# A dynamic convolution and an int8 convolution: two chunks convolved together with 64x32 and 32x32 tiles, and full-array matmuls in the second

## The chip, the cores and the metric

One core of one Trainium2 chip. The metric is device time of one execution in microseconds; the kernel before takes 4310.03 us, the median of three runs (4309.67 to 4334.14).

## The reference

Two layers on x of shape (16, 16, 512, 512), fp32. Each normalizes its input over groups of two channels and adds a 3x3 convolution of it to the input. The first one's kernels are mixed per image from three experts, with weights from the pooled input; the second convolves integers of 8 bits.

```python
# layer 0: _gn over groups of 2 channels, then
pooled = x.mean(axis=(2, 3))
routing = jax.nn.softmax(pooled @ fc_w.T + fc_b, axis=1)
kernels = jnp.einsum('bn,noihw->boihw', routing, w_experts)
xp = jnp.pad(x, ((0, 0), (0, 0), (1, 1), (1, 1)), mode='reflect')
out = conv(xp, kernels) + bias            # one kernel set per image
# layer 1: _gn again, then
scale_input = jnp.max(jnp.abs(x)) / 128.0 # over the whole batch
x_q = jnp.round(jnp.clip(x / scale_input, -127, 127))
out = conv(x_q, weight_int8) * (scale_input * scale_weight) + bias   # zero padding
# both: x = x + layer(_gn(x))
```

## The kernel before

An image is cut into 16 chunks (KC) of 32 rows. A chunk lies in SBUF as 128 partitions (four quadrants of 32: two rows by 16 channels) by four places (G) of 514 columns. So a quadrant and a place name a pair of rows, and neighbouring pairs lie in neighbouring quadrants. 256 chunks (N) make the batch.

**Stage 1** runs over the images. The residual and the normalization are folded into the weights w32, which DVE and PE work out for the next image while the present one is convolved (`statistics`, `late_means`, `variance`, `logits`, `routing` on DVE, small matmuls at L453 to L466 on PE). For chunk k PE runs `tops` (L415) and `bottoms` (L430), each 48 fp32 matmuls of 32x32 tiles and 512 columns, into the half k % 2 of the PSUM tile `acc` (each half is four banks). Between them stands a wait for all of tops (L495), because two row groups of the array may not add into one bank at a time. ACT moves the half to y[k % 2] (L356) and squares it (L361), DVE takes the maximum (L655), and SP stores y to `mid` in HBM with one DMA of 1 MB (L239). ACT may write y[k % 2] again once the store of chunk k - 2 has landed (L354). SP's queue also loads x: when chunk k is convolved, its slot gets a chunk of the next image (L226 to L232), in order, ahead of the store of chunk k.

**The bridge** joins the maxima and variances of all images to one scale.

**Stage 2** runs over the chunks of `mid`. SP loads a chunk seven ahead (L259), ACT scales it to y (L392), DVE makes integers of it (L763, L765), bf16, in q16. PE runs `conv1` (L520): four phases of 36 matmuls of 32x32 tiles, each bf16 with 512 columns, with a wait for the phase before (L541), since the tiles of one phase never share a bank across row groups. DVE adds the result to the chunk in two halves (L778), SP stores it (L253). DVE's order for chunk n is: first half of L778, the integers of chunk n + 3, second half. PE may start chunk n when DVE has done n - 2 (L523).

Of the kernel before, what the change touches and what calls it, by code (L numbers as in the profile page):

```python
# [17 lines left out]
LEAD = 4  # L18
LEAD1 = 3
# [6 lines left out]
TAPS1 = 9 * T  # L26
# [9 lines left out]
def conv_preact_pair(nc, x, ends, w_experts, fc, columns, w_int8, consts, out):  # L36
# [6 lines left out]
    mid = nc.dram_tensor("mid", [N, P, CW], f32).ap()  # L43

    with ExitStack() as ctx:
# [10 lines left out]

        xs = sb("xs", [P, SLOTS, G * WP])

        ends_x = sb("ends_x", [T, 2, 2, WP])
# [7 lines left out]
        w_ints = sb("w_ints", [P, TAPS1])  # L67
# [79 lines left out]
        tops_done = sem("tops_done")  # L147
# [32 lines left out]
        phase_done = sem("phase_done")  # L180
# [12 lines left out]
        with nc.Block() as block:  # L193

            @block.sync
            def _(sp):
                for to, of in ((w_ints[:], w_int8), (cst[:], consts), (fcw[:], fc), (cols[:], columns)):
                    sp.dma_start(to, of).then_inc(consts_in, 16)
# [12 lines left out]
                for u in range(2):  # L211
                    sp.sem_inc(mid_out[u], 16)
# [7 lines left out]

                def image(b, odd, left):
                    for k in range(KC):
                        n = b * KC + k

                        if left > 1 or (left == 1 and k < KC - LEAD):
                            sp.wait_ge(conv_done, 16 * n + 16)  # L226
                            if k < KC - LEAD:
                                load_x(b + 1, k + LEAD, 1 - odd)
                            else:
                                load_x(b + 2, k - (KC - LEAD), odd)  # L230
                                if k == KC - 1:
                                    load_ends(b + 2, odd)  # L232
                        elif left == 0:
                            if k < 2:
                                sp.wait_ge(mid_out[k], 16 * (KC // 2 + 1))
                            sp.wait_ge(conv_done, 16 * n + 16)
                            sp.dma_start(xs[:, k, 0:CW], mid[k]).then_inc(first_in, 16)
                        sp.wait_ge(y_done, n + (1 + AHEAD))
                        sp.dma_start(mid[n], y[:, k % 2, :]).then_inc(mid_out[k % 2], 16)  # L239
# [7 lines left out]
                for u in range(2):  # L247
                    sp.wait_ge(mid_out[u], 16 * (N // 2 + 1))

                def step1(b, j, u, loads):  # L250
# [3 lines left out]
                    if loads:  # L254
# [5 lines left out]
                                     mid[b * KC + j * RING + (u + AHEAD1)]).then_inc(mid_in[(u + AHEAD1) % RING], 16)  # L260
# [90 lines left out]
            def _(act):  # L351
                def evacuate(b, k, odd):
                    n = b * KC + k
                    act.wait_ge(mid_out[k % 2], 16 * (b * (KC // 2) + (k // 2 + 1)))  # L354
                    act.wait_ge(conv_done, 16 * n + 16)
# [39 lines left out]
                for u in range(2):  # L395
                    act.wait_ge(mid_out[u], 16 * (N // 2 + 1))
# [10 lines left out]
            def _(pe):  # L407
# [7 lines left out]
                def tops(k, odd):  # L415

                    for dx in range(3):
                        for a in range(G):
                            for r in range(G):
                                if k == 0 and a == 0 and r == 0:  # L420
                                    rows = ends_x[:, odd, 0, :]
                                else:
                                    rows = rows_of(k, odd)[quadrant(r), a, :]
                                at = (k % 2 * G + r) * W
                                made = nc.tensor.matmul(acc[quadrant((a + r) % G), at:at + W], w32[quadrant(r), odd, dx * T:(dx + 1) * T],  # L425
                                                        rows[:, dx:dx + W], start=(dx == 0), stop=False)
                                if dx == 2:
                                    made.then_inc(tops_done, 1)
# [91 lines left out]
                def conv1(b, j, u, first, last):  # L520
# [7 lines left out]
                    def cell(r, bank, phase, tap, col, place, chunk, ends_phase):  # L528
# [6 lines left out]
                        if ends_phase:  # L535
                            made.then_inc(phase_done, 1)
# [363 lines left out]
```

## Time and profile before

| | us |
|---|---|
| median of three runs | 4310.03 |
| profiled execution | 4343.2 |
| its span, first to last instruction | 4341.4 |
| PE busy | 3154.5 (73%) |
| DVE busy | 2566.3 (59%) |
| ACT busy | 1580.4 (36%) |
| DMA moved | 1089 MB, mean 251 GB/s |
| mean granted TensorE clock | 0.878 of 2.4 GHz |

Busy time of PE counts overlapping matmuls once; with small tiles up to 16 run at a time, so a busy PE need not be a full one. PEld is the weight load that goes ahead of each matmul. An fp32 matmul shows as two of each. "Idle before" is the time that an engine stood still ahead of a group, and "issue" means that nothing in the kernel released it.

### The profile page before, as it was taken

The numbers are of one execution on the slowest core, as the hardware profiler recorded it, in microseconds if no ns is written. First come the engines' busy times: TensorE is split into PE (matmuls) and PEld (weight loads), VectorE is DVE, ScalarE is ACT, GpSimd is POOL, SyncE is SP. The second block draws the span as 40 slices with busy tenths as digits, with TensorE's granted clock in tenths as the row PEclk, the third lists the DMA queues.
The fourth block names the chain that finished last, engine by engine and source line by source line (L and its number), as shares of the span: only waits on it lengthen the run. The fifth ranks groups of instructions, "written<-read, shape, count | busy, mean of one in ns | idle before, by whom it ended". The sixth has DMA issues, their size and how long they took to land.

```text
span 4341.4 us, 189249 instructions
## 1 busy us (share of the span) xinstructions
PE 3154.5 (73%) x86342; PEld 1536.1 (35%) x86342; DVE 2566.3 (59%) x2775; ACT 1580.4 (36%) x1057; POOL 133.5 (3%) x438
## 2 busy tenths in 40 slices
PE   3888988888888898898995565666555665555555
PEld 2444444444444444444452222222222222222222
DVE  7655655656556565565525565676456566655655
ACT  1444444444444444444543222232222222222221
POOL 0000000000000000000000000000000000000000
PEclk9999999999999999999997777787677777777777
DMA  7666666666666666676663676877567787767766
GB/s 289 250 237 243 249 237 244 248 235 249 245 231 243 220 254 254 229 260 240 233 257 139 247 280 242 310 296 266 215 255 271 262 305 274 261 242 267 272 247 239
DMA packets 149676, 1089.24 MB, mean 251 GB/s; under 512 B 16977, under 2 KB 17105, under 8 KB 17873
## 3 DMA queue, kind: packets, MB, share of 16 engines
q1 hardware_dynamic: 148944, 1077.89, 66.9%
q8 instruction: 655, 10.73, 1.0%
q14 instruction: 77, 0.62, 0.0%
HBM read 540.95 MB, written 536.87 MB: 248 GB/s over the span
## 4 chain that ended last, share of the span: by engine, by line
issue 54%; PE 38%; DVE 5%; POOL 3%; DMA 1%; DVEq 0%; POOLq 0%; ACT 0%; SPq 0%; ACTq 0%
PE acc L532 29%; PE acc L425 4%; PE acc L445 4%; DVE xs L778 2%; DVE y L763 2%; POOL rstd L290 1%; POOL diff L285 1%; DMA xs<-in_x 1%; DVE bn L581 1%; DVE xs L765 0%; POOLq L283 0%; DVEq L784 0%; POOL masked L304 0%; DVEq L778 0%; DVE w L635 0%
## 5 line engine op out<-in xcount | busy, mean ns | idle before, releaser
L532 PE MATMUL acc<-xs,w 32*32 32x512 bf16 x36768 | 1193.3, 474 | 829.7 <-issue 435.0
L425 PE MATMUL acc<-xs,w 32*32 32x512 f32 x24480 | 1091.6, 608 | 95.4 <-issue 94.9
L778 DVE SCALAR_TENSOR_TENSOR xs<-acc,out_scale,xs 128x1024 f32 (+1 forms) x512 | 654.8, 1281 | 775.4 <-PE acc L532 774.5
L445 PE MATMUL acc<-xs,w 32*32 32x512 f32 x24480 | 975.4, 601 | 156.7 <-issue 102.6
L392 ACT ACTIVATE y<-xs,q_bias,q_scale 128x2048 f32 x256 | 536.1, 2094 | 1474.6 <-DVE xs L765 1399.3
L532 PEld LDWEIGHTS acc<-xs,w 32*32 32x32 bf16 x36768 | 524.5, 96 | 1498.3 <-issue 1427.2
L655 DVE TENSOR_REDUCE maxs<-squared 128x2048 f32 (+1 forms) x256 | 584.6, 2284 | 736.2 <-ACT squared L361 731.3
L356 ACT ACTIVATE y<-acc,y_bias 128x2048 f32<-128x2048 f32 x256 | 503.4, 1966 | 1092.0 <-PE acc L445 1092.0
L425 PEld LDWEIGHTS acc<-xs,w 32*32 32x32 f32 x24480 | 592.6, 104 | 440.1 <-issue 287.4
L581 DVE BATCH_NORM_STATS2 bn<-xs 128x6 f32<-128x512 f32 x1024 | 629.8, 679 | 34.0 <-DMA xs<-in_x 30.5
L445 PEld LDWEIGHTS acc<-xs,w 32*32 32x32 f32 x24480 | 388.6, 103 | 700.2 <-issue 622.1
L361 ACT ACTIVATE squared<-y,minus_mean 128x2048 f32<-128x2048 f32 x256 | 512.6, 2002 | 31.7 <-ACT y L356 6.0
L765 DVE TENSOR_SCALAR xs<-y 128x2048 bf16<-128x2048 f32 x256 | 314.7, 1229 | 8.7
L763 DVE TENSOR_SCALAR y<-y 128x2048 f32<-128x2048 f32 x256 | 311.6, 1217 | 2.5 <-ACT y L392 2.5
L285 POOL TENSOR_TENSOR diff<-xs 128x8 f32<-128x8 f32 x256 | 51.7, 202 | 1856.0 <-DVE bn L581 1856.0
L425 PE MATMUL acc<-ends_x,w 32*32 32x512 f32 x96 | 60.8, 752 | 23.8 <-issue 16.7
L608 DVE COPY gs<-acc 128x50 f32<-128x50 f32 x16 | 3.4, 211 | 95.6 <-PE acc L454 95.6
L290 POOL TENSOR_TENSOR rstd<-var,minus_half 128x17 f32<-128x17 f32 x16 | 48.9, 3059 | 172.9 <-DVE var L610 172.9
L366 ACT ACTIVATE expo<-logit 128x3 f32<-128x3 f32 x16 | 3.3, 204 | 131.2 <-DVE logit L626 131.2
L445 PE MATMUL acc<-ends_x,w 32*32 32x512 f32 x96 | 49.9, 599 | 0.0
L361 ACT ACTIVATION_READ_ACCUMULATOR squared<-y,minus_mean (+1 forms) x256 | 47.7, 186 | 0.0
L532 PE MATMUL acc<-no_row,w 32*32 32x512 bf16 x96 | 45.3, 604 | 0.0
(85 smaller groups left out, 262.7 us busy)
## 6 DMA issues: line engine op xcount, KB each, us to landing
xs<-in_x SPq DMA_DIRECT2D x256, 1028.0 KB, 5.7
mid<-y SPq DMA_DIRECT2D x256, 1024.0 KB, 7.1
xs<-mid SPq DMA_DIRECT2D x256, 1024.0 KB, 7.8
out<-xs SPq DMA_DIRECT2D x256, 1024.0 KB, 5.0
ends_x<-in_ends SPq DMA_DIRECT2D x16, 128.5 KB, 5.8
cst<-in_consts SPq DMA_DIRECT2D x1, 440.0 KB, 3.0
we<-in_w_experts SPq DMA_DIRECT2D x1, 288.0 KB, 11.5
w_ints<-in_w_int SPq DMA_DIRECT2D x1, 144.0 KB, 2.2
```

The costliest lines, as they stand in the source:

```text
L285: nc.gpsimd.tensor_tensor(diff[:, odd, i * G:(i + 1) * G, :], rows[:, :, 0:2], rows[:, :, W:W + 2], ALU.subtract).then_inc(diff_done, 1)
L356: nc.scalar.activation(y[:, k % 2, :], acc[:, k % 2 * CW:(k % 2 + 1) * CW], ACT.Identity, bias=y_bias[:, odd:odd + 1]).then_inc(y_done, 1)
L361: nc.scalar.activation(squared[:, k % 2, :], y[:, k % 2, :], ACT.Square, bias=minus_mean[:, bass.ds(b, 1)], accum_out=squares[:, bass.ds(n ...
L392: nc.scalar.activation(y[:, u % 2, :], xs[:, j * RING + u, 0:CW], ACT.Identity, scale=q_scale[:, bass.ds(b, 1)], bias=q_bias[:, bass.ds(b, ...
L425: made = nc.tensor.matmul(acc[quadrant((a + r) % G), at:at + W], w32[quadrant(r), odd, dx * T:(dx + 1) * T], rows[:, dx:dx + W], start=(dx ...
L445: made = nc.tensor.matmul(acc[quadrant((a + bank) % G), at:at + W], w32[quadrant(r), odd, (3 + dx) * T:(4 + dx) * T], rows[:, dx:dx + W], ...
L532: made = nc.tensor.matmul(acc[quadrant(col), at:at + W], w8[quadrant(r), tap * T:(tap + 1) * T], for_rows[:, tap % 3:tap % 3 + W], start=( ...
L581: last = nc.vector.bn_stats(bn[:, odd, i * G + a, :], rows[:, a, 1:W + 1])
L655: nc.vector.tensor_reduce(out=maxs[:, bass.ds(n, 1)], in_=squared[:, k % 2, :], axis=AX, op=ALU.max).then_inc(range_done, 1)
L763: nc.vector.tensor_scalar(y[:, u % 2, :], y[:, u % 2, :], QMAX, ROUND, ALU.min, ALU.add).then_inc(clipped_done, 1)
L765: nc.vector.tensor_scalar(q16[:, u * G:(u + 1) * G, 1:W + 1], y[:, u % 2, :].rearrange("p (b w) -> p b w", b=G), ROUND - QMAX, ROUND, ALU. ...
L778: nc.vector.scalar_tensor_tensor(out=kept, in0=made, scalar=out_scale[:], in1=kept, op0=ALU.mult, op1=ALU.add).then_inc(out_done, 1)
```

## The change

In stage 1 two chunks are convolved together. Image rows are taken in pairs. The pairs at an even place need four input rows that all lie in one half of the partitions, so one 64x32 tile does what took two 32x32 ones (`evens`); they fill the first half of acc. The pairs at an odd place need rows of both halves, and keep 32x32 tiles, in two steps with a wait between them (`odds`); they fill the second half of acc. So y's two halves now hold even and odd pairs of two chunks, no longer one chunk each. The store puts them into the chunks' order in `mid`: eight DMAs of 32 partitions for each half. In that order each place of a chunk holds four pairs that follow each other across all 128 partitions, so stage 2 can use the whole array: 12 matmuls of 128x128, then 12 of 32x32 for the pair above and 12 for the pair below, with one wait between these. SP frees both chunks of a pair at once and issues: eight stores of the even half, the load of the first chunk, eight stores of the odd half, the load of the second. The stage-2 weights grow from 9 x 32 to 1728 columns and are loaded into `squared`, which is free at the start.

```diff
...
-TAPS1 = 9 * T
+TAPS1 = 3 * G * P + 6 * T
+EDGE = 3 * G * P
...
-    mid = nc.dram_tensor("mid", [N, P, CW], f32).ap()
+
+    mid = nc.dram_tensor("mid", [N, P * CW], f32).ap()
+    mid_chunks = mid.rearrange("n (p w) -> n p w", p=P)
+    mid_pairs = mid.rearrange("(d h) (p w) -> d h p w", h=2, p=P)
...
-        w_ints = sb("w_ints", [P, TAPS1])
+        w_ints = squared[:, 0, 0:TAPS1]
...
+                def store(b, d, e):
+
+                    sp.wait_ge(y_done, b * KC + (2 * d + e + 1 + AHEAD))
+                    for i in range(2):
+                        for to in range(G):
+                            a = (to - 2 * i - e) % G
+                            rows = slice(to * T, (to + 1) * T)
+                            sp.dma_start(mid_pairs[b * (KC // 2) + d, :, rows, a * W:(a + 1) * W].rearrange("h r w -> r h w"),
+                                         y[rows, e, 2 * i * W:(2 * i + 2) * W].rearrange("r (h w) -> r h w", h=2)).then_inc(mid_out[e], 16)
+
                 def image(b, odd, left):
...
-                        sp.wait_ge(y_done, n + (1 + AHEAD))
-                        sp.dma_start(mid[n], y[:, k % 2, :]).then_inc(mid_out[k % 2], 16)
+                    for d in range(KC // 2):
+                        store(b, d, 0)
+
+                        for c in (2 * d, 2 * d + 1):
+                            if c % 2 == 0:
+                                sp.wait_ge(conv_done, 12 * KC * b + 24 * (d + 1))
+                            if left > 1 or (left == 1 and c < KC - LEAD):
+                                if c < KC - LEAD:
+                                    load_x(b + 1, c + LEAD, 1 - odd)
...
+                            if c % 2 == 0:
+                                store(b, d, 1)
...
-                    act.wait_ge(mid_out[k % 2], 16 * (b * (KC // 2) + (k // 2 + 1)))
-                    act.wait_ge(conv_done, 16 * n + 16)
+                    act.wait_ge(mid_out[k % 2], SENT * (b * (KC // 2) + (k // 2 + 1)))
+                    act.wait_ge(conv_done, 12 * n + (12 if k % 2 else 8))
...
+                def evens(d, odd, h):
 
                     for dx in range(3):
...
+                        for q in range(G):
+                            for i in range(2):
+                                half = slice(2 * i * T, 2 * (i + 1) * T)
+                                if d == 0 and h == 0 and q == 0 and i == 0:
+                                    rows = ends_x[half, odd, 0, :]
                                 else:
...
+                                    rows = rows_of(2 * d + h, odd)[half, q, :]
+                                at = (2 * i + h) * W
+                                made = nc.tensor.matmul(acc[quadrant((2 * i + q) % G), at:at + W], w32[half, odd, dx * T:(dx + 1) * T],
+                                                        rows[:, dx:dx + W], start=(dx == 0), stop=(dx == 2))
+                                if h == 1 and dx == 2:
+                                    made.then_inc(conv_done, 1)
+
+                def odds(d, odd, second):
+
 
                     for dx in range(3):
...
+                        for q in range(G):
+                            for i in range(2):
+                                for lower in range(2):
+                                    h = lower ^ second
+                                    r = (2 * i + 1 + lower) % G
+                                    c, place = 2 * d + h, q
+                                    if r == 0:
+                                        c, place = (c, q + 1) if q < G - 1 else (c + 1, 0)
+                                    rows = rows_of(c, odd)[quadrant(r), place, :] if c < KC else ends_x[quadrant(0), odd, 1, :]
+                                    at = (G + 2 * i + h) * W
+                                    made = nc.tensor.matmul(acc[quadrant((2 * i + 1 + q) % G), at:at + W],
+                                                            w32[quadrant(r), odd, (3 + dx) * T:(4 + dx) * T], rows[:, dx:dx + W],
+                                                            start=(second == 0 and dx == 0), stop=(second == 1 and dx == 2))
+                                    if dx == 2:
+                                        made.then_inc(conv_done if second else firsts_done, 1)
...
-                        tops(k, odd)
+                        if k % 2 == 0:
+                            evens(k // 2, odd, 0)
+                        else:
+                            odds(k // 2, odd, 0)
...
-                        pe.wait_ge(tops_done, 16 * n + 16)
-                        settled()
-                        bottoms(k, odd)
+                        if k % 2 == 0:
+                            evens(k // 2, odd, 1)
+                        else:
+
+                            pe.wait_ge(firsts_done, 8 * n + 8)
+                            settled()
+                            odds(k // 2, odd, 1)
...
+                    for a in range(G):
+                        for dx in range(3):
+                            nc.tensor.matmul(acc[:, at(a)], w8[:, (3 * a + dx) * P:(3 * a + dx + 1) * P], far(a)[:, dx:dx + W],
+                                             start=(dx == 0), stop=(dx == 2))
+                    for dx in range(3):
+                        for a in range(G):
+                            r, to = quadrant((a + 2) % G), quadrant(a)
+                            made = nc.tensor.matmul(acc[to, at(a)], w8[r, EDGE + dx * T:EDGE + (dx + 1) * T], far(a - 1)[r, dx:dx + W],
+                                                    start=False, stop=(dx == 2), skip_group_check=True)
+                            if dx == 2:
+                                made.then_inc(above_done, 1)
+
+                    pe.wait_ge(above_done, G * n + G)
                     settled()
...
+                    for dx in range(3):
+                        for a in range(G):
+                            r, to = quadrant((a + 1) % G), quadrant((a + 3) % G)
+                            made = nc.tensor.matmul(acc[to, at(a)], w8[r, EDGE + (3 + dx) * T:EDGE + (4 + dx) * T], far(a + 1)[r, dx:dx + W],
+                                                    start=False, stop=(dx == 2), skip_group_check=True)
+                            if dx == 2:
+                                made.then_inc(below_done, 1)
...
```

## Rows read from the trace of the kernel before

**Rows 1.** Windows: two stages; then PE, PEld, DVE, ACT, POOL, clock, DMA share, GB/s.
```profile
62.00:2296.00 2234.00, 1957.49 (x49456) 1008.65 (x49437) 1275.12 (x1637) 1038.84 (x796) 119.56 (x405) 0.99 0.66 242
...
2320.00:4341.00 2021.00, 1193.25 (x36864) 524.39 (x36864) 1232.97 (x1020) 529.86 (x253) 0.00 (x0) 0.76 0.70 259
```

**Rows 2.** Timeline of DVE, stage 2: start, us, operation, count, idle before.
```profile
3011.03 1.28 DVE L778 SCALAR_TENSOR_TENSOR xs<-acc,out_scale,xs 128x1024 f32 x1 [0.71 <-PE acc L532]
...
3014.62 2.55 DVE L778 SCALAR_TENSOR_TENSOR xs<-acc,out_scale,xs 128x1024 f32 x2
```

**Rows 3.** Timeline of PE, stage 2, full clock and then half clock.
```profile
3023.75 0.86 PE L532 MATMUL acc<-xs,w 32*32 32x512 bf16 x36 [0.47 <-PE acc L532]
...
3033.32 0.59 PE L532 MATMUL acc<-xs,w 32*32 32x512 bf16 x13 [2.99 <-issue]
3034.24 2.69 PE L532 MATMUL acc<-xs,w 32*32 32x512 bf16 x72 [0.33 <-PE acc L532]
3037.36 1.05 PE L532 MATMUL acc<-xs,w 32*32 32x512 bf16 x36 [0.43 <-PE acc L532]
3038.89 0.39 PE L532 MATMUL acc<-xs,w 32*32 32x512 bf16 x3 [0.49 <-PE acc L532]
3041.61 1.49 PE L532 MATMUL acc<-xs,w 32*32 32x512 bf16 x33 [2.32 <-issue]
...
3121.77 1.50 PE L532 MATMUL acc<-xs,w 32*32 32x512 bf16 x36 [0.47 <-PE acc L532]
```

**Rows 4.** DMA, instruction queue: packets, MB; 500 to 1500 us, then 3000 to 3500 us.
```profile
q8 instruction: 179, 2.93, 1.1%
...
q8 instruction: 62, 1.02, 0.9%
```

**Rows 5.** Windows of stage 2 without stops, with stops, and one of full DMA load.
```profile
3000.00:3025.00 25.00, 16.41 (x696) 8.64 (x684) 22.82 (x19) 8.38 (x4) 0.00 (x0) 0.99 0.82 320
3025.00:3075.00 50.00, 26.36 (x672) 10.57 (x682) 22.84 (x20) 10.47 (x5) 0.00 (x0) 0.63 0.65 236
3012.00:3025.00 13.00, 8.47 (x360) 4.31 (x351) 12.18 (x11) 4.19 (x2) 0.00 (x0) 1.00 1.01 402
```

**Rows 6.** Timeline of PE, stage 1: the bottoms of two chunks in a row.
```profile
1521.50 3.67 PE L445 MATMUL acc<-xs,w 32*32 32x512 f32 x95 [0.29 <-PE acc L425]
...
1528.84 3.40 PE L445 MATMUL acc<-xs,w 32*32 32x512 f32 x96 [0.20 <-PE acc L425]
```

**Rows 7.** Timeline of PE at the change of image, stage 2.
```profile
3061.81 1.46 PE L532 MATMUL acc<-xs,w 32*32 32x512 bf16 x27 [6.42 <-issue]
3065.98 0.63 PE L532 MATMUL acc<-xs,w 32*32 32x512 bf16 x9 [2.71 <-issue]
```

**Rows 8.** Timeline of PE's weight loads: after a wait, in a stream, at another shape.
```profile
1528.81 0.56 PEld L445 LDWEIGHTS acc<-xs,w 32*32 32x32 f32 x33 [1.08 <-issue]
...
1530.57 0.77 PEld L445 LDWEIGHTS acc<-xs,w 32*32 32x32 f32 x31 [0.21 <-issue]
...
1605.38 0.30 PEld L453 LDWEIGHTS acc<-spread,cst 128*128 128x128 f32 x2 [0.84 <-issue]
```

**Rows 9.** Timeline of SP's queue, stage 1: the issue of a store.
```profile
1534.73 0.36 SPq L239 DMA_DIRECT2D mid<-y  x1
```

**Rows 10.** Windows of the start: loads of x, then we, then ends_x.
```profile
10.00:50.00 40.00, 0.00 (x0) 0.00 (x0) 39.26 (x64) 0.00 (x0) 3.02 (x15) 1.00 1.02 409
...
45.00:45.50 0.50, 0.00 (x0) 0.00 (x0) 0.47 (x2) 0.00 (x0) 0.00 (x0) 1.00 1.05 410
...
46.50:47.00 0.50, 0.00 (x0) 0.00 (x0) 0.50 (x2) 0.00 (x0) 0.00 (x0) 1.00 1.18 207
```

**Rows 11.** Page, groups of instructions: the evacuation; busy us, mean ns, idle, releaser.
```profile
L356 ACT ACTIVATE y<-acc,y_bias 128x2048 f32<-128x2048 f32 x256 | 503.4, 1966 | 1092.0 <-PE acc L445 1092.0
```

**Rows 12.** Page, DMA issues: count, KB each, median us to landing.
```profile
mid<-y SPq DMA_DIRECT2D x256, 1024.0 KB, 7.1
...
w_ints<-in_w_int SPq DMA_DIRECT2D x1, 144.0 KB, 2.2
```

More of the change, by code:

```diff
@@ L18 @@
 LEAD = 4
+SENT = 8 * 16
 LEAD1 = 3
@@ L512, in _, with at @@
                 nc.tensor.matmul(small_odd[:, 2 * P:2 * P + 1], ones_row[:], peak0[:], start=True, stop=True).then_inc(groups_ready, 1)
-                def opens(cell_bank, col, phase):
-                    rows = {0: (0, 1, 2), G - 1: (0, -1, 2)}.get(cell_bank, (-1, 0, 1))
-                    phases = [(cell_bank - col - d) % G for d in rows]
-                    return phase == min(phases), phase == max(phases)
                 def conv1(b, j, u, first, last):
                     n = b * KC + j * RING + u
-                    half = u % 2 * G
+                    def at(place):
+                        return slice((u % 2 * G + place) * W, (u % 2 * G + place + 1) * W)
@@ L803, in _taps, with _shifts @@
     return weights.reshape(kernels.shape[:-4] + (T, T))
-def _sets(kernels, row_pairs):
+def _shifts(kernels, rows):
     import numpy as np
-    sets = [_taps(kernels, rows, (0, 1), shift) for rows in row_pairs for shift in range(3)]
-    return np.concatenate([np.concatenate(sets, axis=-1)] * G, axis=-2)
+    return np.concatenate([_taps(kernels, rows, (0, 1), shift) for shift in range(3)], axis=-1)
 def _first_conv(kernels):
-    return _sets(kernels, ((-1, 0), (1, 2)))
+    import numpy as np
+    upper, lower = _shifts(kernels, (-1, 0)), _shifts(kernels, (1, 2))
+    return np.concatenate([np.concatenate([upper, lower], axis=-1), np.concatenate([lower, upper], axis=-1)] * 2, axis=-2)
 def _second_conv(kernels):
-    return _sets(kernels, ((0, 1), (-2, -1), (2, 3)))
+    import numpy as np
+    own, above, below = (_shifts(kernels, rows) for rows in ((0, 1), (-2, -1), (2, 3)))
+    weights = np.zeros((G, T, TAPS1), kernels.dtype)
+    for a in range(G):
+        for dx in range(3):
+            for into in range(G):
+                for step, tile in ((0, own), (-1, above), (1, below)):
+                    if 0 <= into + step < G:
+                        first = (3 * a + dx) * P + (into + a) % G * T
+                        weights[(into + step + a) % G, :, first:first + T] = tile[:, dx * T:(dx + 1) * T]
+    weights[:, :, EDGE:EDGE + 3 * T] = above
+    weights[:, :, EDGE + 3 * T:] = below
+    return weights.reshape(P, TAPS1)
 def _wide(a):
@@ L841, in _image @@
     a = a.reshape(B, KC, G, 2, C, G, W)
-    pairs = [a[:, :, (i + j) % G, :, :, j, :] for i in range(G) for j in range(G)]
+    pairs = [a[:, :, (j + i) % G, :, :, i, :] for i in range(G) for j in range(G)]
     return np.ascontiguousarray(np.stack(pairs, axis=2).transpose(0, 4, 1, 2, 3, 5)).reshape(B, C, H, W)
```

116 lines of the change are left out of this document (30 added, 86 removed).

## The prediction

> **What bounds the kernel now.** I read the stages first, then the groups of instructions, then single stretches. The windows [rows 1] cut the 4341.4 us span into a start (62 us), stage 1, the first convolution (2234 us), a bridge (24 us) and stage 2, the second convolution (2021 us). Per chunk, of 256, that is 8.73 us and 7.89 us. In neither stage is an arithmetic engine full: PE is busy for 88% of stage 1 and 59% of stage 2, DVE for 57% and 61%, the DMA engines for 66% and 70%. So the reader has to ask what makes PE late.
>
> In stage 2 DVE needs 4.87 us a chunk: it starts one at 3011.03 us and the next, the second L778 of the pair that starts at 3014.62, 1.28 us after that. Ahead of a chunk it waits for L532, here 0.71 us [rows 2]. PE works in phases of 36 matmuls on 12 tiles. A phase takes 0.86 us and a wait of 0.47 us at the full clock, 1.50 and 0.47 us at half of it [rows 3]; four phases are 5.3 or 7.9 us. But phases are also cut in the middle by idle stretches of 2.3 to 3.0 us that nothing in the kernel explains ("issue"), and one of them ends at about every 124th matmul: in [rows 3], 13 + 72 + 36 + 3 = 124 lie between the stops at 3033.32 and 3041.61. The DMA table shows what that is: 62 instruction packets of 16 KB in 500 us [rows 4], one in 8.1 us, so about 256 instructions (a matmul and its weight load are two) for each packet. PE runs out of instructions. The stops also take the clock down: it is 0.99 in 3000 to 3025 us, which has no stop, and 0.63 in the next 50 us, which has several [rows 5].
>
> Stage 1 has the same disease, milder. An fp32 matmul is two records, so a chunk has 192 pairs of weight load and matmul, and 179 packets come in 1000 us [rows 4]: 1.55 for each chunk. An undisturbed chunk takes 7.34 us, from 1521.50 to 1528.84 [rows 6]; the mean is 8.73. The clock is 0.99 there throughout [rows 1].
>
> **The change, stage 2.** 144 tile matmuls in four phases become 12 of 128x128 and 2 x 12 of 32x32, with one semaphore wait between the last two groups. The instructions fall from 288 to 72 a chunk, so a packet lasts 3.6 chunks instead of one: the fetch stops inside a chunk go.
>
> PE's new time has no row of its own, so I build it. A phase puts three matmuls on each tile; halving the clock adds 1.50 - 0.86 = 0.64 us, that is three times 0.213 us. So a 512-column bf16 matmul costs 0.213 us at full clock and 0.427 us at half, and a group has 0.22 us of its own. Then a chunk is (2.56 + 0.22) for the 12 full ones, 1.33 for the first edge group with its wait and 0.86 for the second: 4.97 us; at half clock 5.12 + 0.22 + 1.97 + 1.50 = 8.81 us. That a full-array matmul streams like a tile's is my choice; the other end is that they don't overlap at all, 12 x 0.39 us (three alone, at 3038.89 in [rows 3]) in the place of 2.56, 7.1 us a chunk.
>
> DMA is not changed here: 2.10 MB a chunk. At full load the queues moved 402 GB/s with a share of 1.01 [rows 5], so 5.22 us. With DVE at 4.87, PE at 4.97 and DMA at 5.22, DMA becomes the bound by a little. PE holds only two halves of PSUM, so engines this close will disturb each other; I take 5.5 us, 1408 us for 256. PE also stops where its loops jump: 6.42 us and 2.71 us around an image's end [rows 7]. Half of the sum is covered by the chunk ahead: 16 x 4.6 = 73 us. Stage 2: 1481 us, 540 less. If DVE, DMA and PE mesh perfectly and nothing stops it is 256 x 5.22 = 1336; with full matmuls that don't overlap, 256 x 7.1 = 1818.
>
> **The change, stage 1.** Tile time stays: for two chunks there were 192 matmuls on 16 tiles, 12 on each; now there are 48 on eight tiles of 64x32 (6 each) and 96 on 16 tiles (6 each). Again 12 on each. The instructions fall from 768 to 576 for two chunks, a quarter of the packets: 0.39 less a chunk. The whole of 8.73 - 7.34 = 1.39 us set against 1.55 packets gives 0.90 us for one, so 0.35 us a chunk, 90 us saved. That is the upper price, since part of the 1.39 us is the chain between images; if it were all chain nothing is saved.
>
> Drains: before, two chunks have two semaphore waits (tops to bottoms), where weight loading stands still for 1.08 us against 0.21 us inside a stream [rows 8]: 0.85 us each. After, one such wait is left (odds, first to second), but PE now changes tile shape twice, from 32x32 to 64x32 and back. A change of shape is in the trace at L453, where a 128x128 weight load waits 0.84 us [rows 8]: 0.6 us over the stream. So 1.7 us become 0.85 + 1.2 = 2.05 us for two chunks, +45 us in all. The ends are no cost for a change of shape (-109 us) and 0.84 us in full (+106 us). The Trainium skill says in TensorEngine Tiling (Array Packing), Key Properties, that a change of tiling mode drains TensorE while changing tile does not; by it the two changes are charged as I do, and without it stage 1 would be 154 us shorter than I say.
>
> Stores: one DMA of 1 MB with 8 KB pieces becomes eight of 128 KB with 2 KB pieces, each from 32 partitions. SP issues one in 0.36 us [rows 9], so 2.9 us a chunk instead of 0.36, on a queue that has one load beside it in 8.7 us; hidden. What waits behind them: the load of the second chunk of a pair now stands behind eight stores and ACT's second evacuation, some 5 us later than before; it is wanted more than ten chunks later, except the last of an image, for whose statistics L453 waits once an image. I give that nothing; the full 5 us would be 80 us. The moved bytes are the same, but their rate is not. Small pieces cost little: the load of we, in 2.3 KB pieces, ran at 410 GB/s [rows 10]. The two loads of ends_x, 32 partitions each, came behind it and moved 207 GB/s with the share at 1.18. So 32 partitions get half the rate. If the stores do too, they take 1.05 MB / 0.207 = 5.1 us, and with a load at 409 GB/s (2.6 us) DMA needs 7.7 us a chunk; if stores from different partitions overlap, 5.2 us. 7.7 is under 8.7: no new bound, but the queues are 88% busy and instruction packets wait in them. I add 0.1 us a chunk, 26 us.
>
> y is safe: its evacuation, eight issues and landing are about 2 + 2.9 + 7 us [rows 11, 12], and a half is wanted again after two chunks, 17 us.
>
> Stage 1: 2234 - 90 + 45 + 26 = 2215 us. The start gets a larger w_ints (0.74 MB more at 409 GB/s, 2 us): 64 us. The bridge stays at 24.
>
> **Sum.** 64 + 2215 + 24 + 1481 = 3784 us against a span of 4341.4. The profiled execution took 4343.2 us, the median of the runs is 4310.03, a ratio of 0.992. So 3755 us.
>
> **The rivals.**
> - Stage 1 gains in earnest (0.10): shape changes and fetches both at the cheap end, 7.6 us a chunk, 1946 us; 3490 us. For it: fewer instructions in the same tile time. Against: two of three drains are new.
> - Stage 1 gets bound by DMA (0.12): the half-rate stores fill the queues (7.7 us), the stops of 1.39 us and the later loads come on top, to 9.6 us a chunk, 2458 us; 4000 us. For it: [rows 10]. Against: eight stores take turns on all partitions.
> - Stage 2's clock alternates (0.10): PE now waits for DMA, and stops took the clock down before [rows 5]. Half of the chunks at 8.81 us: 256 x 7.15 + 73 = 1904 us; 4175 us. Against: the gaps that come from waiting are 0.3 to 0.5 us, those that brought it down were 2 us and more.
> - Slower: stage 2 never leaves the half clock (0.05): 256 x 8.81 + 73 = 2328 us; 4600 us. It decides from 7.9 us a chunk on. Against: in [rows 5] it returned when the phases ran without a stop.
> - Slower: the eight stores run one after another (0.03). A lone load of 144 KB takes 2.2 us to land [rows 12]; eight of these are 17.6 us a chunk, 4506 us for stage 1; 6030 us. Against: the two of ends_x in a row moved 207 GB/s, 0.63 us for 128 KB, so the wait for landing overlaps. The Trainium skill, DMA: Bandwidth & Descriptors, Bandwidth, has as a rule to batch to 1 MiB or more, since small transfers pay mostly their fixed cost; by that rule the change is a loss unless, as the trace has it, fixed costs overlap.
>
> **How the numbers follow.** The forecast has 0.60, its own range 3640 to 3880. The other cases are above. The range 3490 to 4080 leaves out the alternating clock, both slow cases and half of the case in which stage 1 gains, 0.2 in all. Under 1% can't be told from no change here. Slower 0.08, within 1% 0.02 (the alternating clock at its worst), faster 0.90.
>
> **What would show it.** Stage 2 at 5.2 to 5.8 us a chunk, DMA share above 0.9, PE clock above 0.9 and nearly no "issue" idle at L532's successors; about 17 instruction packets in 500 us where there are 62. Stage 1 at 8.4 to 8.9 us a chunk, with weight-load gaps of about 0.8 us at both changes of shape, about 15% fewer stops, and DMA share at 0.85 or more though the GB/s stay at 240. I am wrong if stage 1 falls below 8 us (then drains or fetches were priced wrongly), if its DMA share stays at 0.66 (stores don't run at half rate), or if the clock in stage 2 is below 0.9.

## The result and the profile after

| | before | after |
|---|---|---|
| median of four runs, us | 4319.84 (4309.67 to 4334.14) | 3407.82 (3391.26 to 3418.25) |
| span of the profiled execution, us | 4341.4 | 3410.1 |
| stage 1, us (a chunk) | 2234 (8.73) | 1947 (7.61) |
| bridge, us | 24 | 24 |
| stage 2, us (a chunk) | 2021 (7.89) | 1376 (5.37) |

The ratio is 0.788, with a 95% interval of 0.784 to 0.793. The direction was forecast, but the time lies below the range (3490 to 4080). Against my sum of 3784 us the span is 374 us shorter: 268 in stage 1 (2215 forecast), 105 in stage 2 (1481 forecast) and 1 in the start.

Windows of the changed kernel: stage 1 and stage 2, with the columns of [rows 1].
```profile
63.00:2010.40 1947.40, 1720.96 (x37168) 669.85 (x37168) 1267.91 (x1637) 1039.42 (x795) 120.02 (x405) 0.96 0.87 277
...
2034.40:3410.10 1375.70, 1146.91 (x9216) 408.65 (x9216) 1235.17 (x1020) 530.34 (x253) 0.00 (x0) 0.97 0.96 378
```
Both stages now use the DMA engines much more, at 0.87 and 0.96. In stage 2 the granted clock went from 0.76 to 0.97, and PE runs 9216 matmuls in the place of 36864. DVE is busy for 90% of that stage. In stage 1 the clock went the other way, from 0.99 to 0.96.

PE at the start of stage 2, to be read against [rows 3]: a chunk at half clock, then chunks at full clock.
```profile
2034.43 5.30 PE L559 MATMUL acc<-xs,w 128*128 128x512 bf16 x12 [8.68 <-DVE xs L786]
...
2046.85 2.77 PE L559 MATMUL acc<-xs,w 128*128 128x512 bf16 x12 [0.70 <-DVE xs L799]
2049.55 0.83 PE L564 MATMUL acc<-xs,w 32*32 32x512 bf16 x12
...
2051.63 2.77 PE L559 MATMUL acc<-xs,w 128*128 128x512 bf16 x12 [0.18 <-DVE xs L799]
```
The prices that had no row of their own were right: the 12 full matmuls take 2.77 us (2.78 built) and 5.30 us at half clock (5.34 built). Here PE waits for DVE, and a chunk follows after 4.8 us (2051.63 - 2046.85), near the 4.87 us that DVE needs. From 2041 us on PE has no idle stretch at "issue" in stage 2: all its idle time of note is behind DVE (L799) or its own edge matmuls (L564).

The DMA table in 500 to 1500 us and in 2400 to 2900 us, against [rows 4].
```profile
q8 instruction: 156, 2.56, 1.0%
...
q1 hardware_dynamic: 26442, 192.60, 99.0%
...
q8 instruction: 1, 0.02, 0.0%
```
In stage 2 one instruction packet came in 500 us, where there had been 62 and I had expected 17. PE has twelve chunks written out in its loop over the images, 12 x 72 = 864 matmuls and weight loads where there had been 12 x 288 = 3456. In these 500 us it goes through that loop more than five times on one packet. So its instructions aren't fetched again, and its jumps show no stop. The queues are 99% full and move 385 GB/s. Stage 1 fetches 156 packets with 131 loads of a chunk, 1.19 for a chunk; I had counted 1.55 - 0.39 = 1.16.

PE in stage 1, one undisturbed pair of chunks: evens, odds first, odds second, and the next evens; then the wait at an image's end, the 48 records behind it, and 48 records a little later.
```profile
1362.08 5.42 PE L446 MATMUL acc<-xs,w 64*32 64x512 f32 x96
1367.43 3.40 PE L465 MATMUL acc<-xs,w 32*32 32x512 f32 x96
1371.32 3.40 PE L465 MATMUL acc<-xs,w 32*32 32x512 f32 x96 [0.48 <-PE acc L465]
1374.65 5.40 PE L446 MATMUL acc<-xs,w 64*32 64x512 f32 x96
...
1398.61 0.66 PE L473 MATMUL acc<-spread,cst 128*128 128x48 f32 x2 [7.28 <-DVE spread L625]
...
1399.56 5.37 PE L446 MATMUL acc<-xs,w 64*32 64x512 f32 x48
...
1415.38 2.81 PE L446 MATMUL acc<-xs,w 64*32 64x512 f32 x48
```
A pair takes 12.57 us (1374.65 - 1362.08), 6.3 a chunk, and no stop cuts it. That is below even the 7.34 us that I had called undisturbed. Behind the wait of 7.28 us at an image's end the clock is at 1.2 GHz (0.50 in 1399.5 to 1404.5 us), and 48 records of the evens take 5.37 us in the place of 2.81. In the trace the clock stands at 1.2 GHz for 137 us of stage 1, before the change for 55.

The waits of the changed kernel: total us, times, longest. PE's idle time at "issue" is where the stops show.
```profile
ACT y L412 <- DMA xs<-mid: 735.5, 225, 4.6
DVE bn L602 <- DMA xs<-in_x: 521.1, 199, 7.8
...
PE acc L559 <- DVE xs L799: 159.6, 233, 2.0
ACT y L376 <- DMA mid<-y: 140.0, 51, 5.4
...
PE acc L473 <- DVE spread L625: 113.7, 16, 53.0
...
PE acc L446 <- issue: 65.5, 36, 5.0
...
PE acc L465 <- issue: 37.8, 39, 2.3
```
The same waits of the kernel before:
```profile
PE acc L425 <- issue: 111.7, 115, 4.4
PE acc L445 <- issue: 102.6, 93, 2.2
...
PE acc L453 <- DVE spread L604: 51.8, 1, 51.8
...
DVE bn L581 <- DMA xs<-in_x: 30.5, 31, 2.9
```
In stage 2 ACT waits for loads. In stage 1 there are two waits that I had priced at nothing. DVE's statistics wait 521 us for x (L602, before L581) and pass some of it on to L473 (before L453): one of L473's waits, 53.0 us, lies in the start, as the 51.8 us before, so stage 1 has 61 us in 15 waits where it had none. And ACT waits 140 us until the stores have freed y. PE's idle time at "issue" in stage 1 fell from 214 us in 208 waits to 103 us in 75.

The page's DMA issues, and SP's queue in stage 1, against [rows 9] and [rows 12].
```profile
mid<-y SPq DMA_DIRECT2D x2048, 128.0 KB, 4.3
```
```profile
1499.71 4.52 SPq L237 DMA_DIRECT2D mid<-y  x8
1504.48 0.92 SPq L213 DMA_DIRECT2D xs<-in_x  x1
1506.24 5.21 SPq L237 DMA_DIRECT2D mid<-y  x8
...
1512.82 6.18 SPq L237 DMA_DIRECT2D mid<-y  x8
```
Eight stores take SP 4.5 to 6.2 us here, not 8 x 0.36 = 2.9.

### The profile page after: what moved, and what is told of

It reads as the page before. It is cut to its first block, busy times and chain, and to the rows that moved or that the text cites. A ratio compares the mean times of both kernels' runs of the same rounds, so it can differ in the third digit from the quotient of the medians.

```text
span 3410.1 us, 112690 instructions
## 1 busy us (share of the span) xinstructions
PE 2871.4 (84%) x46406; PEld 1081.3 (32%) x46406; DVE 2561.9 (75%) x2775; ACT 1581.6 (46%) x1057; POOL 134.0 (4%) x438
## 4 chain that ended last, share of the span: by engine, by line
issue 49%; DMA 18%; PE 16%; DVE 9%; POOL 3%; ACT 3%; SPq 1%; DVEq 0%; POOLq 0%; ACTq 0%
DMA xs<-mid 16%; PE acc L559 5%; PE acc L465 5%; DVE xs L799 4%; PE acc L446 4%; DVE y L784 3%; ACT y L412 2%; PE acc L574 1%; PE acc L564 1%; POOL rstd L310 1%; DMA xs<-in_x 1%; POOL diff L305 1%; DVE bn L602 1%; SPq L273 1%; SPq L237 0%
## 5 line engine op out<-in xcount | busy, mean ns | idle before, releaser
L602 DVE BATCH_NORM_STATS2 bn<-xs 128x6 f32<-128x512 f32 x1024 | 631.3, 681 | 522.5 <-DMA xs<-in_x 521.1
L465 PE MATMUL acc<-xs,w 32*32 32x512 f32 x24480 | 925.5, 600 | 94.1 <-PE acc L465 51.4
L559 PE MATMUL acc<-xs,w 128*128 128x512 bf16 x3072 | 741.7, 392 | 168.5 <-DVE xs L799 159.6
L446 PE MATMUL acc<-xs,w 64*32 64x512 f32 x12192 | 785.5, 624 | 39.8 <-issue 39.4
L799 DVE SCALAR_TENSOR_TENSOR xs<-acc,out_scale,xs 128x1024 f32 (+1 forms) x512 | 641.5, 1279 | 45.3 <-PE acc L574 42.8
L465 PEld LDWEIGHTS acc<-xs,w 32*32 32x32 f32 x24480 | 396.7, 103 | 607.1 <-issue 537.4
L559 PEld LDWEIGHTS acc<-xs,w 128*128 128x128 bf16 x3072 | 285.7, 100 | 622.3 <-issue 308.7
L446 PEld LDWEIGHTS acc<-xs,w 64*32 64x32 f32 x12192 | 244.0, 110 | 500.2 <-issue 497.5
L574 PE MATMUL acc<-xs,w 32*32 32x512 bf16 x3024 | 212.5, 376 | 61.8 <-PE acc L564 61.8
L564 PE MATMUL acc<-xs,w 32*32 32x512 bf16 x3024 | 211.9, 378 | 0.0
L574 PEld LDWEIGHTS acc<-xs,w 32*32 32x32 bf16 x3024 | 67.0, 90 | 207.4 <-issue 181.3
L473 PE MATMUL acc<-spread,cst 128*128 128x48 f32 x32 | 9.1, 377 | 113.7 <-DVE spread L625 113.7
L564 PEld LDWEIGHTS acc<-xs,w 32*32 32x32 bf16 x3024 | 55.8, 90 | 129.4 <-issue 102.2
L446 PE MATMUL acc<-ends_x,w 64*32 64x512 f32 x96 | 54.4, 709 | 27.1 <-issue 26.0
```

The costliest lines, as they stand in the source:

```text
L446: made = nc.tensor.matmul(acc[quadrant((2 * i + q) % G), at:at + W], w32[half, odd, dx * T:(dx + 1) * T], rows[:, dx:dx + W], start=(dx == ...
L465: made = nc.tensor.matmul(acc[quadrant((2 * i + 1 + q) % G), at:at + W], w32[quadrant(r), odd, (3 + dx) * T:(4 + dx) * T], rows[:, dx:dx + W],
L559: nc.tensor.matmul(acc[:, at(a)], w8[:, (3 * a + dx) * P:(3 * a + dx + 1) * P], far(a)[:, dx:dx + W], start=(dx == 0), stop=(dx == 2))
L574: made = nc.tensor.matmul(acc[to, at(a)], w8[r, EDGE + (3 + dx) * T:EDGE + (4 + dx) * T], far(a + 1)[r, dx:dx + W], start=False, stop=(dx ...
L602: last = nc.vector.bn_stats(bn[:, odd, i * G + a, :], rows[:, a, 1:W + 1])
L799: nc.vector.scalar_tensor_tensor(out=kept, in0=made, scalar=out_scale[:], in1=kept, op0=ALU.mult, op1=ALU.add).then_inc(out_done, 1)
```

## The experiments

Stage 1 is cut the same way in all runs, from 63 us to 3.5 us ahead of the bridge's square root on POOL: 2237 us before, 1951 us after. Where no interval stands, the time is that of one run; the four runs of the changed kernel lie up to 27 us apart.

**The second conv's bound.** From the second image on, stage 2 loads half of each line of columns from mid, so its input is incomplete:
```
-    sp.dma_start(xs[:, ..., 0:CW],
-                 mid_chunks[b * KC + j * RING + (u + AHEAD1)]) ...
+    sp.dma_start(xs[:, ..., 0:HALF],
+                 mid_chunks[b * KC + j * RING + (u + AHEAD1), :, 0:HALF]) ...
```


> The changed kernel with stage 2's loads from mid cut to half of their columns (old data in the rest), from the second image on. Theory A (DMA is what bounds stage 2 now, at 5.37 us a chunk and a share of 0.96): stage 2 falls from 1376 us to DVE's 4.9 us a chunk, 1250 to 1290 us, with a share near 0.8 and ACT's 735 us of waiting for xs<-mid gone. Theory B (DVE and PE in turns are the bound and DMA only fills up): stage 2 stays within 1350 to 1380 us.

3315.03 us. The window of its stage 2, one of its waits, and a window of the changed kernel:
```profile
2047.00:3313.20 1266.20, 1116.05 (x9216) 399.79 (x9215) 1225.09 (x1020) 529.92 (x253) 0.00 (x0) 1.00 0.90 311
```
```profile
ACT y L412 <- DVE xs L786: 712.4, 254, 5.4
```
```profile
2434.00:2634.00 200.00, 161.59 (x1337) 57.97 (x1334) 181.30 (x151) 77.55 (x37) 0.00 (x0) 1.00 1.00 390
```
Stage 2 falls from 1376 to 1266 us, 4.95 a chunk, and ACT no longer waits for DMA. The clock (0.97 there, 1.00 here) isn't what did it: in the last window the changed kernel has 1.00 too and still takes 5.4 us a chunk (1337 matmuls of 36 a chunk in 200 us). So DMA bounds it, by 0.4 us a chunk, and DVE is next: it is busy for 1225 of the 1266 us.

**Stage 1 with its DMA load taken off.** Three kernels load, but for the first image and four chunks of the second, only 256 columns of each chunk of x, so their x is incomplete: the kernel before (where c is called k), the changed one, and the changed one with the 64x32 tiles undone (the even row pairs by 32x32 tiles in two steps, as the odd ones).
```
-    sp.dma_start(xs[:, slot_of(c, odd), :], x[b, c]) ...
+    sp.dma_start(xs[:, slot_of(c, odd), 0:cols], x[b, c, :, 0:cols]) ...
...
-    load_x(b + 1, c + LEAD, 1 - odd)
+    load_x(b + 1, c + LEAD, 1 - odd, 256)
```


> The kernel before with the loads of x inside the loop of stage 1 cut to 256 of 2056 columns, the rest of the slot keeping old data (same work of the engines, other values). The DMA share of stage 1 falls from 0.66 to about 0.38. Theory A (PE's stops are instruction packets that come late because the DMA queues are full of data): the stops shrink and stage 1 falls from 2234 us to 1850 to 2050 us. Theory B (a packet takes its time whatever the queues carry; only how fast PE uses instructions up matters): stage 1 stays within 2180 to 2240 us.

> The changed kernel with the loads of x inside the loop of stage 1 cut to 256 of 2056 columns (old data in the rest), as e10_before_small_load does it to the kernel before, which then had no stops in stage 1 and took 1914 us for it, 7.0 us a chunk. What is left between the two is PE's own time. Theory A (PE itself is faster by the 64x32 tiles, 12.5 us for an undisturbed pair against 14.0): stage 1 at 1700 to 1780 us, 150 to 200 us less than 1914. Theory B (the step of the prediction: two changes of tile shape cost more than the wait that went): stage 1 at 1910 to 1960 us.

> e2_evens_32 (pairs of chunks, even pairs in 32x32 tiles in two steps) with the same short loads. Theory A (the 64x32 tiles make PE's gain, working on two chunks at once makes none): stage 1 within 25 us of the 1914 us of e10_before_small_load. Theory B (pairing the chunks saves PE time by itself): 1850 us or less.

3992.75, 3180.51 and 3339.89 us. Windows of stage 1 of the three, in that order:
```profile
63.00:1976.60 1913.60, 1825.71 (x49456) 1093.61 (x49424) 1270.88 (x1637) 1042.64 (x798) 119.56 (x405) 0.99 0.45 169
```
```profile
63.00:1796.40 1733.40, 1612.46 (x37168) 673.94 (x37168) 1266.14 (x1638) 1042.91 (x798) 120.02 (x405) 0.98 0.69 186
```
```profile
63.00:1959.60 1896.60, 1805.11 (x49456) 1107.99 (x49456) 1268.21 (x1637) 1042.60 (x798) 119.53 (x405) 0.99 0.65 172
```
The kernel before loses 323 us of stage 1 (2237 to 1914) by shorter loads alone. Its instruction packets in 500 to 1500 us, its PE and its idle time at "issue" show why:
```profile
q8 instruction: 214, 3.51, 1.5%
```
```profile
1110.18 3.40 PE L445 MATMUL acc<-xs,w 32*32 32x512 f32 x96 [0.30 <-PE acc L425]
1113.24 3.78 PE L425 MATMUL acc<-xs,w 32*32 32x512 f32 x96
1117.18 3.40 PE L445 MATMUL acc<-xs,w 32*32 32x512 f32 x96 [0.15 <-PE acc L425]
```
```profile
PE acc L425 <- issue: 40.6, 23, 4.6
...
PE acc L445 <- issue: 1.0, 2, 0.7
```
It fetches as many packets as ever (214 for 133 loads, 1.6 a chunk), but of 214 us in 208 idle stretches 42 us in 25 are left, and a chunk takes 7.00 us (1117.18 - 1110.18). So most of the stops are not the price of a packet. They are the time by which a fetch comes late when the queues are loaded.

With the load off, the change's own parts on PE can be read: pairing the chunks with 32x32 tiles gives 17 us (1914 to 1897), which single runs can't tell from nothing, and the 64x32 tiles give 163 us (1897 to 1733). The full loads then cost the changed stage 1 218 us (1733 to 1951), where they cost the old one 323.

**The same undo with full loads.** The core of the edit:
```
-    made = nc.tensor.matmul(acc[quadrant((2 * i + q) % G), at:at + W], w32[half, odd, dx * T:(dx + 1) * T], ...
+    for h in range(2):
+        r = 2 * i + (h ^ second)
...
+        made = nc.tensor.matmul(acc[quadrant((2 * i + q) % G), at:at + W], w32[quadrant(r), odd, dx * T:(dx + 1) * T], ...
...
+    pe.wait_ge(firsts_done, 16 * n + 16)
```


> The changed kernel with the even pairs in 32x32 tiles again, in two steps of 48 matmuls with a wait between them as the odd pairs have: the 64x32 tiles alone are undone, the order of stores and stage 2 stay. Theory A (the gain of stage 1 comes from the tiles: no wait inside the evens, six slots in one stream, a quarter fewer instructions to fetch): a pair returns to about 14.0 us undisturbed and 17 us with its stops, stage 1 to 2200 us or more. Theory B (the gain comes from working two chunks at once, with less waiting between PE and ACT): stage 1 stays under 2050 us.

3628.73 us, and 2170 us for stage 1, just short of the 2200 us expected with the tiles as the cause. PE there:
```profile
1375.09 3.33 PE L466 MATMUL acc<-xs,w 32*32 32x512 f32 x89 [0.18 <-PE acc L466]
1379.76 0.63 PE L466 MATMUL acc<-xs,w 32*32 32x512 f32 x4 [1.34 <-issue]
```
With 32x32 tiles throughout, stops are back: 152 us at "issue" in 141 waits, against 103 in 75. The 64x32 tiles are worth 219 us here (2170 to 1951) against 163 us with short loads, so some 56 us of their gain come only with the load on the queues, under which the stops are.

**Do fewer instructions end the stops?** The changed kernel with 192 semaphore increments more on PE for each pair of chunks, so that it has the instruction rate of the old one.
```
+    pe.sem_inc(pad[i], 1)
+    pe.sem_inc(pad[2 + i], 1)
```


> The changed kernel with 192 semaphore increments that nobody reads spread over PE's matmuls of two chunks of stage 1, so that 768 instructions are fetched for a pair as in the kernel before; the array's work and the waits are unchanged. Theory A (the stops are a matter of how many instructions are fetched): instruction packets rise by a third, from 1.19 to about 1.6 a chunk, and stage 1 rises by 0.3 to 0.9 us a chunk, to 2020 to 2180 us. Theory B (the fetch is not what cost the kernel before its stops): stage 1 stays within 20 us of 1947.

5523.34 us, which answers another question. Weight loads in a stage 1 of 4072 us:
```profile
1015.12 0.14 PEld L447 LDWEIGHTS acc<-xs,w 64*32 64x32 f32 x2 [0.17 <-issue]
1015.43 0.14 PEld L447 LDWEIGHTS acc<-xs,w 64*32 64x32 f32 x2 [0.17 <-issue]
```
Without the increments eight such loads come in 0.43 us (1556.51 to 1556.94 in the weight loads of the next section), so two take 0.11 us. The two increments behind them stretch that to 0.30 us, about 0.1 us for each. Over the whole stage it is (4072 - 1951) / (128 x 192) = 0.09 us. PE became so slow that DMA had room (its share is 0.43), and so the run says nothing on the stops.

**What the stores cost.** One 1 MB store for each chunk as before the change (mid is then in the old order, which the second conv doesn't expect); four stores of 32 partitions in 8 KB pieces; four of 128 partitions in 2 KB pieces (both leave mid in the old order too).
```
-                        for to in range(G):
...
-                            sp.dma_start(mid_pairs[..., rows, a * W:(a + 1) * W]..., y[rows, e, 2 * i * W:(2 * i + 2) * W]...)
...
+                    sp.dma_start(mid_chunks[b * KC + (2 * d + e)], y[:, e, :]) ...        (one store)
...
+                    for to in range(G):                                                   (four of 32 partitions)
+                        rows = slice(to * T, (to + 1) * T)
+                        sp.dma_start(mid_chunks[b * KC + (2 * d + e), rows, :], y[rows, e, :]) ...
...
+                    for part in range(G):                                                 (four of 128 partitions)
+                        sp.dma_start(mid_chunks[b * KC + (2 * d + e), :, part * W:(part + 1) * W],
+                                     y[:, e, part * W:(part + 1) * W]) ...
```


> The changed kernel with each half of y stored by one DMA of 1 MB in 8 KB pieces instead of eight DMAs of 32 partitions; mid is then in the wrong order, so the second convolution works on misplaced rows (same work, other values). Theory A (the stores cost DMA time, and delay evacuations and the loads for the next image's statistics): stage 1 falls from 1947 us to 1800 to 1860 us, the DMA share of stage 1 from 0.87 to about 0.72, the 140 us of ACT waiting for mid<-y go. Theory B (the stores are hidden, and PE's own 12.5 us a pair with its fetch stops is the bound): stage 1 stays within 1920 to 1950 us. Stage 2 stays at 1376 us in both.

> The changed kernel with each half of y stored by four DMAs, one for each 32 partitions, in 8 KB pieces; mid is in the wrong order (same work, other values). One DMA of 128 partitions (e1_one_store) gave stage 1 1846 us and a store 2.8 us of DMA time, the eight of the change 1947 us and about 3.9 us (share times chunk, less the load). Theory A (32 partitions are what slows a store): a DMA rate at full share of about 318 GB/s as in the changed kernel (against 380 in e1_one_store), stage 1 at 1900 to 1950 us. Theory B (the 2 KB pieces or the number of DMAs slow it): about 370 to 380 GB/s at full share, stage 1 at 1840 to 1880 us.

> The changed kernel with each half of y stored by four DMAs of all 128 partitions in 2 KB pieces; mid is in the wrong order (same work, other values). Theory A (32 partitions are what slows a store): about 370 to 380 GB/s at full share and stage 1 at 1840 to 1880 us. Theory B (the 2 KB pieces or the number of DMAs): about 318 GB/s at full share and stage 1 at 1900 to 1950 us.

3296.92, 3409.9 and 3342.43 us. Windows of stage 1, in that order:
```profile
63.00:1905.70 1842.70, 1686.42 (x37168) 670.74 (x37168) 1267.65 (x1637) 1042.66 (x798) 119.51 (x405) 0.98 0.77 293
```
```profile
63.00:2012.00 1949.00, 1721.09 (x37168) 677.34 (x37168) 1267.55 (x1637) 1042.76 (x797) 120.01 (x405) 0.96 0.86 277
```
```profile
63.00:1958.70 1895.70, 1700.87 (x37168) 673.04 (x37168) 1267.96 (x1637) 1042.61 (x798) 119.54 (x405) 0.97 0.85 285
```
The eight stores cost 108 us against one (1951 to 1843). GB/s over share is 380 for one store, 335 for four of 128 partitions and 322 for four of 32; for the eight it is 277 / 0.87 = 318. So neither cause has it alone. Four DMAs of 2 KB pieces cost 53 us over one; four of 32 partitions cost 53 us more and are as slow as the eight.

Where the 108 us lie can be read from PE in stage 1. With one store it idles 50 us at "issue", with eight 103; it waits 10 us at L473's place, with eight 61; and the clock is at 1.2 GHz for 65 us, with eight for 137, which is worth 36 us by my estimate, (137 - 65) / 2, if PE had work throughout. These overlap in part. ACT's wait for y can't be what costs the time: with four stores of 32 partitions it is 5.3 us in the place of 140, and the stage takes the same 1949 us.

**The place of the second load.** Both loads of x of a pair are issued ahead of the stores of y's odd half; in a second kernel the quadrants are also stored in the order 0, 2, 1, 3. What is computed stays the same.
```
...
-                            if c % 2 == 0:
-                                store(b, d, 1)
+                        store(b, d, 1)
```
```
-    for to in range(G):
+    for to in (0, 2, 1, 3):
```


> The changed kernel with SP's stores of the odd half behind both loads of a pair instead of between them. Theory A (the load of the second chunk comes late and holds up the next image's statistics, for which L473 waits 114 us in all against 52 before): that wait falls by about 60 us, stage 1 from 1947 to 1880 to 1920 us, the whole to about 3350 to 3380 us. Theory B (the DMA queues are what is late, not the order): under 15 us of change.

> The changed kernel with both loads of a pair ahead of the odd half's stores (as e3_loads_first, 3306 us) and the eight stores in the order of quadrants 0, 2, 1, 3 instead of 0, 1, 2, 3. Theory A (neighbouring stores from the same half of the partitions get in each other's way, those from different halves don't): the rate at full share rises from about 330 to 350 GB/s or more, ACT's 243 us of waiting for mid<-y fall, and the whole goes to 3270 to 3295 us. Theory B (the order of stores is no matter): within 10 us of 3306.

3305.90 us (four runs, 3302.11 to 3315.4; ratio to the kernel before 0.768, 0.761 to 0.775) and 3290.66 us (four runs, 3286.82 to 3292.51; ratio 0.767, 0.762 to 0.772). The window of stage 1 of the first, and two of its waits:
```profile
63.00:1919.20 1856.20, 1695.94 (x37168) 676.32 (x37167) 1259.84 (x1637) 1041.75 (x798) 119.53 (x405) 0.97 0.88 291
```
```profile
DVE bn L601 <- DMA xs<-in_x: 433.6, 104, 7.3
...
ACT y L375 <- DMA mid<-y: 243.0, 54, 6.4
```
The move alone gives 95 us of stage 1 (1951 to 1856), more than the 27 to 67 us that I expected from the statistics' wait. DVE waits less for x (521 to 434 us), the wait at L473's place falls from 61 to 32 us, and PE's idle time at "issue" from 103 to 51 us. So part of the gain comes from the statistics, and part from fewer stops; why the stops get fewer stays open. The stores are later, so ACT's wait for y grows from 140 to 243 us. With the other order of quadrants that wait is 85.6 us and stage 1 is 1839 us, but the intervals of the two ratios overlap, and the rate at full share is the same (294 / 0.88 = 334 against 291 / 0.88 = 331 GB/s, where I expected 350), so the order by itself stays undecided. Either version is over 100 us faster than the change.

## Why the prediction was wrong

**Stage 2: the mechanism held, two terms were too large.** The instructions fell, the stops went, the clock came back, and DMA became the bound; the rivals of an alternating and of a lasting half clock fell with the 0.97. The step "PE also stops where its loops jump ... 73 us" failed: there is no such stop, since nothing is fetched. The chunk that I took at 5.5 us measured 5.37 (32 us over 256). Together these are the 105 us.

**Stage 1: "Drains ... 1.7 us become 0.85 + 1.2 = 2.05 us for two chunks, +45 us" is the step that failed most.** I read gaps of the weight loads as time of the array. The starts of the matmul groups measure it. Eight tiles of 64x32 get a record each every 0.43 us (1556.51 to 1556.94 in the rows below), so a group of 96 fp32 records is 12 x 0.4275 = 5.13 us of tile time on eight tiles and 2.57 us on 16. In the kernel before with short loads, bottoms follow tops after 3.94 us (1117.18 - 1113.24) and tops follow bottoms after 3.06 us (1113.24 - 1110.18): a wait costs 1.37 us and the boundary without one 0.49, 3.7 us for two chunks. In the changed kernel the three groups last 5.35, 3.89 and 3.33 us from start to start: 0.22 us from evens to odds, 1.32 for the wait, 0.76 from odds back to evens, 2.3 us. So 3.7 us became 2.3, not 1.7 to 2.05: 1.4 x 128 = 179 us gained, and the runs with short loads show it whole as 17 + 163 = 180 us. The step was off by 225 us. The wait that went was priced about right, 0.85 us against 1.37 - 0.49 = 0.88. Two terms were wrong: the changes of shape, 1.2 us in my sum, cost 0.22 + 0.76 = 0.98 us, which is what two boundaries without a wait cost before (2 x 0.49), so nothing on top; and with the wait a whole boundary went, 0.49 us, which I had at nothing.

The weight loads of the changed kernel show what misled me: in evens, before odds first, before odds second (the wait), before evens.
```profile
1556.51 0.16 PEld L446 LDWEIGHTS acc<-xs,w 64*32 64x32 f32 x8 [0.28 <-issue]
1556.94 0.15 PEld L446 LDWEIGHTS acc<-xs,w 64*32 64x32 f32 x8 [0.28 <-issue]
1557.93 0.56 PEld L465 LDWEIGHTS acc<-xs,w 32*32 32x32 f32 x33 [0.84 <-issue]
...
1561.79 0.27 PEld L465 LDWEIGHTS acc<-xs,w 32*32 32x32 f32 x32 [1.33 <-issue]
...
1565.14 0.20 PEld L446 LDWEIGHTS acc<-xs,w 64*32 64x32 f32 x16 [0.84 <-issue]
```
The gap at a change of shape is 0.84 us, as I had said. But evens stream their groups of weight loads every 0.43 us while the array still works on those before, and so most of the gap into the odds is hidden. The rule that I cited from the Trainium skill, TensorEngine Tiling (Array Packing), Key Properties (a change of mode drains TensorE), agrees with the trace in that weight loads pause at both changes; in array time the trace shows no cost of a change beyond that of a plain boundary. The 154 us that I charged by it were not there.

**"0.90 us for one [packet] ... 90 us saved" failed too.** It made a fixed price of what is a lateness. The count was right (1.19 a chunk), but the short loads took most of the stops away at the same count. In the changed kernel the first 96 records of a pair, the evens, last 5.35 us where a group of as many lasted 3.5 on average, so a packet lasts longer and the fetch mostly comes in time. That this is the reason is argued, not shown: the run that was to test it was too slow. The sum that is shown: the full loads cost stage 1 323 us before and 218 after, 105 less, although the stores got dearer by 108. By difference the stops and what hangs on them gave back some 213 us, where I had 90. That split takes the eight stores to cost nothing with short loads, which no run shows by itself. Read directly, PE's idle time at "issue" fell from 214 us to 50 with one store, and the eight stores brought it back to 103.

**"I add 0.1 us a chunk, 26 us" and "I give that nothing" were wrong the other way.** The stores cost 108 us. Their rate was between my ends: 0.87 x 7.6 = 6.6 us of DMA a chunk, between 5.2 and 7.7; they run neither at the full rate nor at half of it. The larger part acts through the order on the queue: SP takes 4.5 us and more for eight issues, with the load behind them. Moving it gives 95 us, for which I had named 80 as the upper end and then taken 0. "y is safe" was wrong as well, as ACT waits 140 us, but no run shows a cost of it: with the loads first it waits 243 us and the stage is shorter. What the sum left out without a word is the clock of stage 1, which it took to stay at 0.99: it was 0.96, some 41 us by the same estimate, (137 - 55) / 2, which lies within the prices above. The rival of eight stores one after another fell; the rule of the Trainium skill, DMA: Bandwidth & Descriptors, Bandwidth, to batch into 1 MiB or more, agrees with the trace in its sign, with 0.4 us a chunk as its price here.

So stage 1 went as the rival said that I gave 0.10 (7.6 us a chunk, 1946 us; measured 7.61 and 1947), but not for its reason alone: 180 us from the boundaries and, by difference, 213 from the stops, less 108 for the stores. That its number was met to 1 us is luck: the 108 us that the stores cost, of which the rival says nothing, happen to make up for gains larger than its own. The total is below even that rival's 3490 us by stage 2's 105 us, less some 25 us for the factor of 0.992: here the span, 3410.1 us, and the median, 3407.8 us, are as good as equal. The rival of a stage 1 bound by DMA (9.6 us a chunk) fell: at 0.87 the queues delay it but don't set its time. The signs that I had named as proof against me, stage 1 under 8 us a chunk, came true; the DMA share at 0.87 was as said.

## What to carry to other kernels

Price a boundary on PE by the starts of the matmul groups on either side of it, not by the gap in the weight loads, which run ahead. Where PE idles at "issue" while instruction packets arrive, compare with the load on the DMA queues before setting a price on a packet; here less traffic cured most of it in stage 1, and in stage 2 a loop of 864 instructions was not fetched again at all, where one of 3456 had been. Where one issue becomes eight, ask what load stands behind them on the queue, and put the load first: here that was worth 95 us, more than a tenth of what the whole change gave.

## What was not expected of the hardware

- An issue on SP that takes 0.36 us by itself takes 4.52 / 8 = 0.57 to 6.18 / 8 = 0.77 us in a row of eight. Full queues are not needed for it: with short loads, where the DMA share of stage 1 is 0.69, eight take 4.7 us.
```profile
1506.26 4.69 SPq L237 DMA_DIRECT2D mid<-y  x8
```
- A semaphore increment costs PE about 0.1 us each in a stream of fp32 matmuls; 192 of them a pair of chunks, some 17 us, doubled stage 1.
- In stage 2 one packet of instructions came in 500 us: the loop over an image, twelve chunks of 72 matmuls and weight loads, is not fetched again.
- Four stores of 32 partitions, in turns over all four quadrants, run at 15% less than one store of 128 (322 against 380 GB/s), and four stores of 128 partitions in 2 KB pieces already at 12% less (335). It is not the half that two loads in a row of the same 32 partitions had shown [rows 10].
